# The opening reordered, the first two slots' keys in memory of their own, and layer 1's reciprocals moved to ScalarE

## The diff under test

Setup: GpSimd no longer sets `qreg` and the ones of `V` (VectorE does, ahead of its first copy), and sets `lift` and `lifts` later. Slot 0's keys are normed, split and written by thirds, by ScalarE and VectorE alone, in the memory of `P`; slot 1's keys and their parts lie in `wide_w` and their lane starts at step -30 (was -48); slot 2's starts at 4 (was 0). Slot 0's values move from steps -83 to -76 to steps -12 to -9. In layer 1 the steps in `LIFTED` go from 19 to 9, and the reciprocal of the sums is taken by ScalarE as exp(-ln(s)), where VectorE had `reciprocal`. Layer 1's weights wait for slot 1's keys to be written.

```diff
 def key_lane(t):
+    if 0 < t < 3:
+        return -30 if t == 1 else 4
     slot, first, _ = KEYS_AT.get(t, (t - 2, 0, None))
...
 def value_steps(t):
+    if t == 0:
+        return 84, 85, 86, 87
...
-LIFTED = (0, 1, 2, 3, 7, 17, 18, 19, 20, 21, 31, 40, 41, 42, 43, 44, 45, 46, 47)
+LIFTED = (2, 4, 18, 20, 21, 41, 43, 45, 47)
...
+        def Kf_of(t):
+            return wide_w[:, :, :].rearrange("p a n -> p (a n)")[:, PARTS * KN // 2:PARTS * KN // 2 + KN] if t == 1 else Kf
+
+        def Kp_of(t):
+            if t > 1:
+                return Kp
+            home = wide_w[:, :, :].rearrange("p a n -> p (a n)") if t else P[:, :, :].rearrange("p a n -> p (a n)")
+            return home[:, 0:PARTS * KN // 2].bitcast(BF16).rearrange("p (a n) -> p a n", a=PARTS)
...
             def keys_out(t):
+                if t == 0:
+                    for ch in range(NCH):
+                        cols = slice(ch * CH, (ch + 1) * CH)
+                        sp.wait_ge(*seen("first_low", ch))
+                        sp.dma_start(scratch_k[0][:, :, cols], Kp_of(0)[:, :, cols]).then_inc(*did("k_out", t, by=16))
+                    return
...
+                sp.wait_ge(*seen("k_out", 1))
                 for n in ("wq", "wk", "wv", "wo"):
                     load(n, 1, "weights_in1")
...
-                              (lift[:, :, :], 0.0), (lifts[:, :, :], 0.0), (lift[STACK:STACK + 1, :, :], 1.0), (lifts[PAD_ROW:PAD_ROW + 1, :, :], 1.0),
-                              (qreg[:, :, H * T:], 0.0), (qreg[STACK:, :, :], 0.0), (qreg[STACK:ROWS, :, :], 1.0),
...
+            def late_setup():
+                yield 3
+                setup((lift[:, :, :], 0.0), (lifts[:, :, :], 0.0), (lift[STACK:STACK + 1, :, :], 1.0), (lifts[PAD_ROW:PAD_ROW + 1, :, :], 1.0))
...
+                    for ch in range(NCH if t == 0 else 0):
+                        cols = slice(ch * CH, (ch + 1) * CH)
+                        yield 16 + 2 * ch
+                        act.wait_ge(*seen("k_normed", t, ch))
+                        act.activation(Kp_of(0)[:, 0, cols], Kf[:, cols], ACT.Copy).then_inc(*did("k_high", t, ch))
+                        yield 17 + 2 * ch
+                        act.wait_ge(*seen("first_rest", ch))
+                        act.activation(Kp_of(0)[:, 1, cols], Kf[:, cols], ACT.Copy).then_inc(*did("k_middle", t, ch))
...
+            def over(s, g):
+
+                if s == B:
+                    act.preload_act_table_set("natural_log_exp_and_others")
+                act.wait_ge(*seen("sums", s, g))
+                act.wait_ge(*seen("heads", s, g))
...
+                act.activation(over_sums[:, :], sums_ps, ACT.Ln).then_inc(*did("sums_log", s, g))
+                act.wait_ge(*seen("sums_log", s, g))
+                act.activation(over_sums[:, :], over_sums[:, :], ACT.Exp, scale=-1.0).then_inc(*did("over", s, g))
...
+            for ap, value in ((qreg[:, :, H * T:], 0.0), (qreg[STACK:, :, :], 0.0), (qreg[STACK:ROWS, :, :], 1.0)):
+                V_.memset(ap, value).then_inc(*did("rows_setup"))
+                dve.wait_ge(*so_far("rows_setup"))
+            for i in (0, 1):
+                V_.memset(V[i][:, :, DH:H * VW:VW], 1.0).then_inc(*did("rows_setup"))
...
+                def rest(ch):
+                    cols = slice(ch * CH, (ch + 1) * CH)
+                    dve.wait_ge(*seen("k_high", t, ch))
+                    V_.tensor_tensor(Kf[:, cols], Kf[:, cols], Kp[:, 0, cols], ALU.subtract).then_inc(*did("first_rest", ch))
+
+                def low(ch):
+                    cols = slice(ch * CH, (ch + 1) * CH)
+                    dve.wait_ge(*seen("k_middle", t, ch))
+                    V_.tensor_tensor(Kp[:, 2, cols], Kf[:, cols], Kp[:, 1, cols], ALU.subtract).then_inc(*did("first_low", ch))
...
             def wide_out(s, g):
 
-                dve.wait_ge(*seen("sums", s, g))
                 if g == 0 and s > B:
                     dve.wait_ge(*full("y", s - 1))
-                m = link(V_.reciprocal(over_sums[:, :], sums_ps), "order_M")
                 dve.wait_ge(*seen("heads", s, g))
-                dve.wait_ge(*m)
+                dve.wait_ge(*seen("over", s, g))
                 V_.tensor_tensor(oT[:, 2 * g * T:(2 * g + 2) * T], wide_ps, over_sums[:, :], ALU.mult).then_inc(*did("oT", s, g))
...
-                if c == 7 and 0 <= ps_ < SLOTS and layer(ps_) == 1:
+                if c == 8 and 0 <= ps_ < SLOTS and layer(ps_) == 1:
                     wide_out(ps_, pg)
```

More of the change, by code:

```diff
@@ L84, in norm_steps @@
 def norm_steps(t):
-    return (14, 14, 16) if t < 2 else (16, 18, 20)
+    return (14, 15, 16) if t == 0 else (14, 14, 16) if t == 1 else (17, 20, 21) if t == 2 else (16, 18, 20)
 def side_at(t):
@@ L94, in value_steps @@
 def value_steps(t):
+    if t == 0:
+        return 84, 85, 86, 87
     return (24, 25, 26, 27) if t in (2 * B, 2 * B + 1) else (13, 16, 18, 20)
 def value_banks(t):
-    return (6, 7, 6, 7) if t in (2 * B, 2 * B + 1) else (6, 7, 7, 7)
+    return (6, 7, 6, 7) if t in (0, 2 * B, 2 * B + 1) else (6, 7, 7, 7)
 def context_in(t):
@@ L398, in keys_out @@
                         sp.wait_ge(*seen(f"ks_in{g}", t - 2))
-                sp.dma_start(scratch_k[t % 2][:, :, 0:KN], Kp).then_inc(*did("k_out", t, by=16))
+                sp.dma_start(scratch_k[t % 2][:, :, 0:KN], Kp_of(t)).then_inc(*did("k_out", t, by=16))
             def keys_in(t, g):
@@ L426, in contexts @@
                     else:
-                        yield STEPS * (t - 3) + max(value_steps(t - 2)) + 2
+                        yield side_at(t - 2) + max(value_steps(t - 2)) + 2
                         sp.wait_ge(*full("v", t - 2, 3))
@@ L525, in _, with setup @@
         def _(pool):
-            for ap, value in ((ones[:, :], 1.0), (half_power[:, :], -0.5), (KS[:, :, KN:], 0.0), (KS[STACK:, :, :], 1.0),
-                              (lift[:, :, :], 0.0), (lifts[:, :, :], 0.0), (lift[STACK:STACK + 1, :, :], 1.0), (lifts[PAD_ROW:PAD_ROW + 1, :, :], 1.0),
-                              (qreg[:, :, H * T:], 0.0), (qreg[STACK:, :, :], 0.0), (qreg[STACK:ROWS, :, :], 1.0),
[L529 to L532, removed]
+            def setup(*what):
+                for ap, value in what:
+                    pool.memset(ap, value).then_inc(*did("pool_setup"))
+                    pool.wait_ge(*so_far("pool_setup"))
+            def late_setup():
+                yield 3
+                setup((lift[:, :, :], 0.0), (lifts[:, :, :], 0.0), (lift[STACK:STACK + 1, :, :], 1.0), (lifts[PAD_ROW:PAD_ROW + 1, :, :], 1.0))
+            setup((ones[:, :], 1.0), (half_power[:, :], -0.5), (KS[:, :, KN:], 0.0), (KS[STACK:, :, :], 1.0),
+                  (MZ[:, :, :, :], 0.0), (V[0][:, :, H * VW:], 0.0), (V[1][:, :, H * VW:], 0.0), (acnt[:, :], 0.0), (MZ[:, :, :, 0:1], 1.0))
             def power(name, s, ap, n):
@@ L543, in keys @@
                     pool.wait_ge(*seen("k_high", t, ch))
-                    pool.tensor_tensor(Kf[:, cols], Kf[:, cols], Kp[:, 0, cols], ALU.subtract).then_inc(*did("k_rest", t, ch))
+                    pool.tensor_tensor(Kf_of(t)[:, cols], Kf_of(t)[:, cols], Kp_of(t)[:, 0, cols], ALU.subtract).then_inc(*did("k_rest", t, ch))
                 for ch in range(NCH):
@@ L548, in keys @@
                     pool.wait_ge(*seen("k_middle", t, ch))
-                    ins = pool.tensor_tensor(Kp[:, 2, cols], Kf[:, cols], Kp[:, 1, cols], ALU.subtract)
+                    ins = pool.tensor_tensor(Kp_of(t)[:, 2, cols], Kf_of(t)[:, cols], Kp_of(t)[:, 1, cols], ALU.subtract)
                     ins.then_inc(*did("k_low", t, ch))
@@ L638, in _ @@
                          lane((STEPS * (t - 1), ones_back(t)) for t in (2 * B, 2 * B + 1)),
-                         lane((key_lane(t), keys(t)) for t in KEYED))
+                         lane(((-2 * STEPS, late_setup()),)),
+                         lane((key_lane(t), keys(t)) for t in KEYED[1:]))
             for j in range(-2 * STEPS, (SLOTS + 2) * STEPS):
@@ L668, in keys @@
                 if l == 0:
-                    yield 10
+                    yield 11 if t == 2 else 10
                     ps = unit(6, "k_ss", t)
@@ L1120, in keys @@
                             act.wait_ge(*seen("max_scores", t - 2, STEPS - 1))
+                        elif t == 1:
+                            act.wait_ge(*seen("k_normed", 0, NCH - 1))
+                        elif t == 2:
+                            act.wait_ge(*seen("first_low", NCH - 1))
+                            act.wait_ge(*seen("k_normed", 1, NCH - 1))
                         elif t:
@@ L1124, in keys @@
                     ps = unit_ps("k", t, ch)[:, 0:CH]
-                    act.activation(Kf[:, cols], ps, ACT.Identity, bias=w["bk", l][:, 0:1]).then_inc(*did("k_biased", t, ch))
+                    act.activation(Kf_of(t)[:, cols], ps, ACT.Identity, bias=w["bk", l][:, 0:1]).then_inc(*did("k_biased", t, ch))
                     if l == 0:
@@ L1139, in keys @@
```

(50 more changed lines are left out.)

## The computation

```python
for l in (0, 1, 2, 3):
    q = heads(layernorm(x) @ Wq[l] + bq)           # 16 heads; of 8 dims in layers 0, 2, 3, of 64 in layer 1
    k, v = heads(ctx @ Wk[l] + bk), heads(ctx @ Wv[l] + bv)
    if l == 0: q, k = rms_norm(q, gq), rms_norm(k, gk)
    x = x + softmax(q @ k.T * scale + mask) @ v @ Wo[l] + bo
    x = x + experts[l](layernorm(x))               # top-k of 8, 40, 16, 8 experts
```

## The kernel as it stood

| | before |
|---|---|
| time, median of 3 (range) | 2458.91 us (2458.85 to 2464.61) |
| the profiled execution's own time, span | 2448.14 us, 2446.4 us |
| PE busy | 2244.4 us (92%) |
| DVE busy | 1796.4 us (73%) |
| ACT busy | 1188.8 us (49%) |
| POOL busy | 792.0 us (32%) |
| chain that ended last | PE 67%, DVE 19%, issue 7%, ACT 4% |

### One profiled run, no edit

The page is one execution under the profiler, slowest core; times in us unless marked ns, Lnnn a source line. Parts: engine busy times, 40 slices in busy tenths (PEclk is TensorE's granted clock), DMA queues, the critical chain, the costliest instruction groups (busy, mean ns, idle before and its releaser), DMA issues.

```text
span 2446.4 us, 47249 instructions
## 1 busy us (share of the span) xinstructions
PE 2244.4 (92%) x17054; PEld 1399.3 (57%) x17054; DVE 1796.4 (73%) x4270; ACT 1188.8 (49%) x2557; POOL 792.0 (32%) x796
## 2 busy tenths in 40 slices
PE   4888999899999999999999898889889999999997
PEld 2456665665655555555555454556555566666666
DVE  2677777786677777777777667877777777777774
ACT  2666665553333333333333334556666665555553
POOL 5211111103457566665657564211111111111000
PEclk7899999999999999999999999999999999999999
DMA  2551222210011010110111033232222332223210
GB/s 77 145 168 48 64 69 68 70 33 35 14 35 48 22 48 22 48 44 26 56 48 36 22 90 121 63 117 69 70 77 79 81 83 79 79 79 79 71 33 3
DMA packets 55477, 154.08 MB, mean 63 GB/s; under 512 B 12701, under 2 KB 17765, under 8 KB 52685
## 3 DMA queue, kind: packets, MB, share of 16 engines
q1 hardware_dynamic: 55244, 151.06, 21.4%
HBM read 123.76 MB, written 27.06 MB: 62 GB/s over the span
## 4 chain that ended last, share of the span: by engine, by line
PE 67%; DVE 19%; issue 7%; ACT 4%; POOL 2%; DMA 1%; SPq 0%; DVEq 0%; ACTq 0%; POOLq 0%
PE bank L988 9%; PE bank L1037 9%; PE bank L940 7%; DVE mxp L1746 7%; PE bank L1016 7%; PE bank L995 4%; PE bank L868 4%; PE bank L807 4%; PE bank L938 3%; PE bank L693 2%; DVE early L1742 2%; PE bank L834 2%; PE bank L666 2%; PE bank L993 1%; PE bank L1025 1%
## 5 line engine op out<-in xcount | busy, mean ns | idle before, releaser
L1278 ACT ACTIVATE P<-bank 128x400 f32<-128x400 f32 x1304 | 642.3, 505 | 787.5 <-PE bank L995 558.9
L1746 DVE TENSOR_REDUCE mxp<-bank 100x1 f32<-100x482 f32 x1152 | 745.8, 655 | 306.8 <-PE bank L940 159.9
L940 PE MATMUL bank<-KS,qreg 97*128 97x482 bf16 x1152 | 433.1, 376 | 67.1 <-DVE mxp L1746 52.9
L633 POOL TENSOR_TENSOR accP<-accP,P 128x400 f32<-128x400 f32 x352 | 366.9, 1042 | 331.2 <-ACT P L1266 200.0
L995 PE MATMUL bank<-qreg,KS 128*128 128x200 bf16 x2304 | 391.0, 251 | 10.7 <-ACT qreg L1295 7.4
L1742 DVE CUSTOM_DVE_ANT_0 early<-bank,early 100x482 f32<-100x482 f32 x384 | 245.6, 656 | 99.2 <-PE bank L940 92.4
L1037 PE MATMUL bank<-P,vreg 128*128 128x400 f32 x768 | 312.6, 502 | 0.8 <-ACT P L1266 0.8
L995 PEld LDWEIGHTS bank<-qreg,KS 128*128 128x128 bf16 x2304 | 218.1, 100 | 160.7 <-ACT P L1278 31.3
L1266 ACT ACTIVATE P<-P 128x400 f32<-128x400 f32 x232 | 124.4, 536 | 381.9 <-DVE P L1771 369.0
L1016 PE MATMUL bank<-P,vreg 128*32 128x300 f32 (+1 forms) x4608 | 269.9, 342 | 2.9 <-ACT P L1278 0.6
L535 POOL TENSOR_TENSOR rstd_S<-rstd_S,half_power 100x1 f32<-100x1 f32 x32 | 17.6, 550 | 660.8 <-DVE rstd_S L1355 660.7
(11 more groups left out here) (241 smaller groups left out, 3423.1 us busy)
## 6 DMA issues: line engine op xcount, KB each, us to landing
KS<-scratch_k SPq DMA_DIRECT2D x288, 90.4 KB
KS<-scratch_odd SPq DMA_DIRECT2D x288, 90.4 KB
ctxT<-in_ctxT SPq DMA_DIRECT2D x31, 768.0 KB, 4.5
scratch_k<-kpreg SPq DMA_DIRECT2D x12, 1084.5 KB, 4.8
scratch_odd<-kpreg SPq DMA_DIRECT2D x12, 1084.5 KB, 4.8
switch_w<-in_swq SPq DMA_DIRECT2D x8, 1280.0 KB, 6.2
switch_w<-in_swv SPq DMA_DIRECT2D x8, 1280.0 KB, 5.8
vreg<-in_ctxN SPq DMA_DIRECT2D x8, 768.0 KB, 4.2
```

The source lines that it names most:

```text
L633: pool.tensor_tensor(dst, dst, src, ALU.add).then_inc(*did("p_added", s, g, c))
L940: mm = pe.matmul(dst, qreg[0:BIAS_ROW + 1, t % 2, own], KS[0:BIAS_ROW + 1, h // 2, cols], start=True, stop=True)
L1278: act.activation(P[0:CW, n, :], bank[c % 2][0:CW, 0:GW], ACT.Exp).then_inc(*did("exp", s, g, c))
L1746: V_.reduce_max(mxp[:, GH * g + i, ch:ch + 1], src, AX).then_inc(*did("max_chunk", t, n))
```

## Expected

The prediction took TensorE to bound layer 1 and latency the opening. From 2458.9 us it took 19 for layer 1 and 14 for the opening: 2426 us, 8 times in 10 between 2405 and 2444.

## Timing with the edit

New time over old: 0.9831, so faster.

| | before | after |
|---|---|---|
| time, median (range) | 2458.88 us (2457.78 to 2464.61, 4 runs) | 2418.01 us (2416.68 to 2421.39, 4 runs) |
| ratio | | 0.9831 (95% interval 0.9813 to 0.9849) |
| the profiled execution's span | 2446.4 us | 2416.0 us |
| first maximum of slot 0, first score | 68.1, 78.7 us | 42.8, 57.3 us |
| layer 1, first to last score | 568.8 to 1456.7: 887.9 us | 545.7 to 1418.3: 872.6 us |

The kernel is 40.9 us faster. Starts of the first and last matmul of a kind (the first one for the maxima of slot 0, called the first maximum here, and a layer's scores) cut the execution into stages: 21.4 us are gained before the first score, 1.7 in layer 0 (490.1 to 488.4), 15.3 in layer 1.

A forecast was written before the change was run, and what follows sets the result against it.

The forecast's parts named there:

- Layer 1 at 26.6 us less stalls: Layer 1: 80 lifts gone at 333 ns save 26.6 us; new TensorE stalls take back 0.9 us a slot, leaving 19.
- So its load stays even: Layer 1: VectorE takes ten more subtractions of 571 ns, gives up four reciprocals of 1400 ns; its load stays even.
- the maxima near 45: Opening: after the change the maxima should start near 45 us, where they started near 69.00.
- the 6 to 9 forecast: Opening: the first layer norm, held by GpSimd's setup until 23.69 us, comes some 6 to 9 us sooner.
- About 10 us of the 24 come back: Opening: slot 0's values and slot 1's norms fall between the maxima on TensorE, returning about 10 of 24 us; 14 remain.
- The slower case: Layer 1: VectorE reaches 80 unlifted subtractions late, holding TensorE 0.7 us each, 56 us: 2474 us; slower by over 0.3%: 0.03.

The follow-up runs named there:

- the new opening alone: All of the change to the opening on the kernel before, with layer 1's 19 lifted steps and VectorE's reciprocal kept: 2434.62 us against 2454.98, ratio 0.9916.
- layer 1's part alone: The list of 9 lifted steps and ScalarE's reciprocals on the kernel before, opening as before: 2446.26 us against 2454.98, ratio 0.9954.

## Review

### Why the prediction was right

The predicted 2426 us against 2418.01 measured: the way and the range were right, and so were the two places of the gain. Both stages came out at another size than predicted, 15.3 us where 19 were counted and 23.1 where 14 were, and that the total came so near is in part luck: the two misses have opposite signs.

**Main cause.** The kernel is 40.9 us faster. 23.1 us of it come before layer 1, 21.4 of them before the first score (78.7 to 57.3 us), because slot 0's keys reach memory 19.2 us sooner: their last write ends at 36.3 instead of 55.5 us. The first maximum follows 6.5 us behind that end where it was 12.6, because slot 1's keys, which were made between the two, are now begun during the write; 3.9 us of the 25.3 so gained come back before the first score. 15.3 us come in layer 1 (887.9 to 872.6), because ten lifting matmuls a slot go away and VectorE, freed of four reciprocals of 1.40 us a slot, takes the subtractions on nearly without holding TensorE. These 38.4 us are shown by both traces and by the parts run alone (with the new opening alone the first score comes at 57.8 us; with layer 1's part alone that layer takes 875.8 us). They cannot be set against the 40.9 us one for one: between the two profiles layers 2 and 3, which the change leaves alone, gave 7.4 us back, and the profiled execution before was 10.7 us faster than its kernel's median. Both lie within what the same work scatters: 960.4 to 974.4 us for those layers, 2447.93 to 2461.12 us for 13 further runs of the kernel before.

**Layer 1 at 26.6 us less stalls: mis-sized, in two terms that partly cancelled.** The prediction took a lift at its mean duration, 333 ns. In the trace the matmul behind a lift starts 0.17 us after it, so by that distance 80 lifts are worth 13.4 us. It then took off 0.9 us a slot, 7.2 in all (which leaves 19.4; it says 19), for new stalls of TensorE. With the reciprocal on ScalarE both times, taking the 80 lifts off gained 11.6 us (884.2 to 872.6), so at most about 2 us went to such stalls. TensorE's idle time in layer 1 fell from 25.8 to 21.7 us. Moving the reciprocal, which the prediction put at nothing, gave the other 3.7.

**"So its load stays even".** The prediction read the exchange of ten subtractions for four reciprocals as a sum of VectorE's busy time, and as a sum it was right: 642.8 us in layer 1 before, 638.6 after. It did not see that the gain hangs on the exchange. With the list of lifts changed and the reciprocals left on VectorE, layer 1 took 889.5 us, no gain at all, and all four reciprocals of a slot were in the chain of waits, where one had been. With the reciprocals moved and the lifts kept it took 884.2, 3.7 us less. Together: 15.3. Over three quarters of the gain belong to neither edit alone. The lifts at the steps in which VectorE divides had been hiding the reciprocals; that is read from the chains of waits, and no run moved those lifts alone.

**The opening: the maxima near 45, right.** Their first matmul came at 42.8 us (68.1 before), VectorE's first maximum at 43.2 (69.0 before). The layer norm came 9.0 us sooner (23.69 to 14.65), at the top of the 6 to 9 forecast. Taken from the new opening alone, whose first score is at 57.8 us: with the setup back on GpSimd it is at 65.3, with the keys split as a whole at 64.7, with the values back at 64.4, of which about 3.0 us are the values and 3.7 a 768 KB load that came to stand ahead of the writes. So each of the three holds a share of the 20.9 us that the new opening gains to the first score. Together these shares are about 17 us; no run puts slot 1's keys back into the buffers that they shared with slot 0's, so what that part is worth is read from the chain alone (12.6 to 6.5 us), and the split and the three writes were undone only together.

**"About 10 us of the 24 come back": the step that failed.** The prediction put slot 0's values and slot 1's norms between the maxima, on TensorE, and took their time off the gain. Between the first maximum and the first score lay 10.6 us before and lie 14.5 now, so 3.9 came back, and layer 0 gained a further 1.7 instead of losing. It added the moved work's time as if TensorE alone set the pace there. The work had nearly the size that it counted: the norms' matmuls are busy for 3.06 us between the two, the values' 24 matmuls for 4.99. But before, VectorE's maxima set the pace, twelve of them in 7.91 us without a gap, while TensorE waited for its banks between its own:

```profile
70.34 0.67 DVE mxp L1746
71.06 0.60 PE bank L940
71.67 0.67 DVE mxp L1746
```

TensorE's busy time in the stretch grew only from 8.95 to 13.06 us, in part because its sixteen matmuls for the maxima shrank from 8.60 to 6.34 us as the mean granted clock there rose from 0.50 to 0.76. With the norms in the stretch but not the values it took 13.9 us at 0.50; with both it takes 14.5 at 0.76. So the norms cost 3.3 us and the values, with the clock that rose beside them, 0.6. How much of that is the clock's and how much is hidden behind VectorE's maxima was not separated. The opening gave 23.1 us where 14 were counted.

**The slower case** supposed that VectorE holds TensorE by 0.7 us at each of the 80 steps. The kernel with the new lifts and the reciprocals left on VectorE is that case in a mild form: its layer 1 took 889.5 us, so VectorE ate the 13.4 us of the lifts, 0.17 us a step.

### What to carry to other kernels

What a matmul is worth on TensorE is the distance from its start to the next one's, read off the timeline; its duration in a table of groups can be twice that (here 0.17 us, which the runs bore out within 2 us of 13.4, against 0.33).

Before work is moved to an engine, look in program order for the long instruction that the old arrangement was hiding: here two edits were worth nothing and 4 us alone, and 15 together.

Work that is moved into another stage need not cost its own busy time there: ask first which engine sets the pace. Here 8 us of matmuls lengthened the stretch by 3.9, with a clock that rose beside them.

A stage that is bound by latency is cut by removing each link of its chain of waits in turn: constants set ahead of the first real work, work that could as well come later, one transfer where the first third could already go. A moved load or store also changes what stands ahead of others in the queue, so look there too.

### What the runs showed of the hardware

- VectorE's copy of the identity to bf16, 128x128, took 5.74 us before (from 6.60) and 5.43 after (from 6.91). Both ended just behind GpSimd's memset of `KS`, which ran from 1.92 to 12.26. In the kernel after, VectorE's own memsets of `qreg` ran beside the same memset and were done in 1.42 and 2.77 us. The Trainium skill describes this (SBUF — State Buffer, Who interferes with whom): a copy in a two-port mode needs the port pair that GpSimd uses and waits while GpSimd holds it, an instruction with at most one SBUF input outside these modes does not. The trace agrees; it does not show in which mode the copy ran. So the start of TensorE at 12.49 us was the same in both kernels, although GpSimd's setup behind that memset had been cut.
- The same 32-partition zero fill took 2.82 us on GpSimd and 1.42 us on VectorE, where the trace shows it as 1628 uint32 elements; VectorE's fill with ones, 3256 bf16 elements a partition, took 2.77.
- TensorE was granted 1.2 GHz in short stretches of layers 2 and 3 in some executions and hardly in others of the same work, a mean granted clock of 0.97 to 1.00. These layers took from 960.4 to 974.4 us over eight profiles, a spread larger than some of the effects looked for here; only stages that ran at full clock, or many timed runs, can be compared.
